# Two key tiles per TensorE step in attention, a seventh tile in GpSimd's sums, interleaved operand planes, and a bisection turned onto the partitions

## The diff under test

- Attention, TensorE: a step now holds two key tiles: the scores of the two next tiles with four maxima matmuls between them, then the value groups of two tiles in a row. The denominators follow the first pair's values directly. The transposition of the maxima moves behind the second maxima matmul of the next head, and the banks of the maxima swap there.
- Attention, GpSimd adds seven tiles (six additions, 0 to 6); the eighth goes to TensorE as it is, and VectorE's sum is gone. VectorE's reciprocal is cut into two halves that stand between maxima reductions, after the sixth and the eighth of the segment.
- Operand planes: the planes of one width row lie on neighbouring partitions, so a head has seven loads and not nine; the key's planes are stored in a rotated order.
- Capacity: the selected probabilities are transposed and sent by eight DMAs so that 16 partitions hold one expert; a bisection step is one comparison with an accumulated count, a matmul with a 0/1 matrix `own` that sums an expert's 16 partitions, and three operations on one column, one of them next to the matmul.

```diff
...
-                        for s, dram in ((0, q3), (1, k3)):
-                            store(g, part, plane, ready, sent, s, dram)
+                        store(g, part, plane, ready, sent, 0, q3)
+                        store(g, (part + 1) % 3, plane, ready, sent, 1, k3)
...
-MAX_PLAN = (0, 3, 0, 3, 3, 3, 3, 1)
-POOL_SUMS = (1, 2, 4, 5, 6)
+TURN = 2
+POOL_SUMS = (1, 2, 3, 4, 5, 6)
...
+            def parts(dram, which):
+                return dram[which, bass.ds(u, 1)].rearrange("a o d t -> (o d) a t")
...
+                sp.dma_start(qa[s][i * 64:(i + 1) * 64, :], parts(q3, slice(i, i + 1)).broadcast_to([DH0, 2, T])).then_inc(operands_in[s], 16)
+                sp.dma_start(ka[s][i * 64:(i + 1) * 64, :], parts(k3, slice(1, 3))).then_inc(operands_in[s], 16)
+            sp.dma_start(qb[s][0:2 * DH0, :], parts(q3, slice(0, 3, 2))).then_inc(operands_in[s], 16)
+            sp.dma_start(kb[s][0:2 * DH0, :], parts(k3, slice(0, 2))).then_inc(operands_in[s], 16)
...
+        def max_bank(s, n):
+
+            return p_m[(s + n + (n >= TURN)) % 2]
+
         def max_half(pe, r, s, n):
 
             u = r * SLOTS + s
+            first = isinstance(u, int) and u == 0
             if n == 0:
                 pe.wait_ge(operands_in[s], (r + 1) * LOADS * 16)
+            if n == TURN:
+                pe.wait_ge(max_read, u * 2 * KT + TURN)
+            elif n == TURN + 1 and not first:
                 pe.wait_ge(max_parts, ONE + u)
-            if n >= 2:
+            elif n > TURN or not first:
                 pe.wait_ge(max_read, u * 2 * KT + n - 1)
-            nc.tensor.matmul(p_m[n % 2][:, :], qa[s][:, (n // 2) * P:(n // 2 + 1) * P],
+            nc.tensor.matmul(max_bank(s, n)[:, :], qa[s][:, (n // 2) * P:(n // 2 + 1) * P],
                              ka[s][:, (n % 2) * HALF:(n % 2 + 1) * HALF], start=True, stop=True).then_inc(max_scores, 1)
 
         def max_turn(pe, r, s):
 
-            pe.wait_ge(max_row, ONE + r * SLOTS + s + 1)
-            nc.tensor.transpose(p_m[0][0:KT, 0:P], rowmax[:, :], c["ident"][:, :]).then_inc(max_T, 1)
+            u = r * SLOTS + s
+            pe.wait_ge(max_row, u + 1)
+            if exists(r, s, 1):
+                pe.wait_ge(max_read, (u + 1) * 2 * KT + TURN - 1)
+            nc.tensor.transpose(turn_bank(s)[0:KT, 0:P], rowmax[:, :], c["ident"][:, :]).then_inc(max_T, 1)
+
+        def turn_bank(s):
...
+            return p_m[(s + 1 + TURN) % 2]
...
             spread(pe, s, 1, c["ones"][:, 0:DH0], sum_p[s % 2], False, False)
-            spread(pe, s, 1, c["ones"][:, 0:DH0], sum_v[s % 2], False, True).then_inc(den_d, 1)
-
-        def key_tile(pe, r, s, k):
-            halves = list(range(sum(MAX_PLAN[:k]), sum(MAX_PLAN[:k + 1]))) if exists(r, s, 2) else []
-            nxt = (r, s, k + 1) if k + 1 < KT else (*after(r, s), 0)
-            for h in range(2):
-                if exists(*nxt[:2]):
-                    score(pe, *nxt, h)
-                if halves:
-                    max_half(pe, *after(r, s, 2), halves.pop(0))
-            if k == 0 and exists(r, s, 1):
-                max_turn(pe, *after(r, s))
-            values(pe, r, s, k)
-            for n in halves:
-                max_half(pe, *after(r, s, 2), n)
+            spread(pe, s, 1, c["ones"][:, 0:DH0], probs[KT - 1], False, True).then_inc(den_d, 1)
...
+        def key_tiles(pe, r, s, k):
+            n = 2 * k
+            for i in (k + 2, k + 3):
+                nxt = (r, s, i) if i < KT else (*after(r, s), i - KT)
+                for h in range(2):
+                    if exists(*nxt[:2]):
+                        score(pe, *nxt, h)
+                    if n == TURN and exists(r, s, 1):
+                        max_turn(pe, *after(r, s))
+                    if exists(r, s, 2):
+                        max_half(pe, *after(r, s, 2), n)
+                    n += 1
+            for i in (k, k + 1):
+                values(pe, r, s, i)
...
         def rest_of_head(pe, r, s):
 
-            for k in range(2, KT):
-                key_tile(pe, r, s, k)
+            for k in range(2, KT, 2):
+                key_tiles(pe, r, s, k)
             if exists(r, s, 1):
-                for k in range(2):
-                    key_tile(pe, *after(r, s), k)
+                key_tiles(pe, *after(r, s), 0)
             denominators(pe, r, s)
...
-                        if k in (3, 7):
-                            act.wait_ge(sum_v_d, SV0 + u)
+                        if k == KT - 1:
+                            act.wait_ge(den_d, DEN0 + u)
...
+        def invert(dve, r, s, half):
...
+            cols = slice(half * Q // 2, (half + 1) * Q // 2)
+            if half == 0:
+                dve.wait_ge(den_d, DEN0 + u + 1)
+                dve.wait_ge(o_d, O0 + u)
+            nc.vector.reciprocal(inv[:, cols], p_o[s % 2][:, 1, cols]).then_inc(inv_d, 1)
...
+            def segment(r, s, last=None):
+
+                ahead, coming = after(r, s, 2), after(r, s)
+                if exists(*coming):
+                    row_maxima(dve, *coming)
+                for n in range(2 * KT):
+                    if n == TURN and exists(*coming):
+                        split_maxima(dve, *coming)
+                    if exists(*ahead):
+                        half_max(dve, *ahead, n)
+                    if last is not None and n in (5, 7):
+                        invert(dve, *last, n // 2 - 2)
+                    if last is not None and n == 9:
+                        normalise(dve, *last)
...
+            pe.wait_ge(hot_d, 1)
+            for b in range(E1 // 2):
+                mm = nc.tensor.transpose(p_turned[:, b, :], p_of[:, 2 * b:2 * b + 2, :].rearrange("p e t -> p (e t)"), c["ident"][:, :])
+            mm.then_inc(pturned_d, 1)
+            pe.wait_ge(own_d, OWN)
+            for k in range(BITS):
+                pe.wait_ge(tried, k + 1)
+                nc.tensor.matmul(p_count[:, 0:1], own[:, :], part[:, :], start=True, stop=True).then_inc(total_d, 1)
+            pe.wait_ge(level_d, 1)
...
+            nc.vector.tensor_tensor(p_of[:, :, :], HOT[:, :, :], BESTP[:, :].unsqueeze(1).broadcast_to(ET), ALU.mult).then_inc(hot_d, 1)
+            step(nc.vector.tensor_scalar(equal[:, :, :], HOT[:, :, :], -1.0, None, ALU.add))
...
+            dve.wait_ge(pturned_d, 1)
+            nc.vector.tensor_copy(turned[:, :, :], p_turned[:, :, :]).then_inc(turned_d, 1)
+            step(nc.vector.tensor_tensor(p_of[:, :, :], p_of[:, :, :], equal[:, :, :], ALU.add))
+            apart(dve, probs_in, E1 * 16, passed)
+            for k in range(BITS):
+                bit = 2.0 ** -(k + 1)
+                nc.vector.tensor_scalar(above[:, :], probs[:, :], trial[:, :], None, ALU.is_ge, ALU.add, accum_out=part[:, :]).then_inc(tried, 1)
+                step(nc.vector.tensor_scalar(base[:, :], trial[:, :], -0.5 * bit if k + 1 < BITS else -bit, None, ALU.add))
+                dve.wait_ge(total_d, k + 1)
+                step(nc.vector.tensor_scalar(rise[:, :], p_count[:, 0:1], float(CAP1), bit, ALU.is_ge, ALU.mult))
+                step(nc.vector.tensor_tensor(trial[:, :], base[:, :], rise[:, :], ALU.add))
+            dve.wait_ge(own_d, OWN)
+            nc.vector.tensor_scalar(level[:, :], first_of[:, :], trial[:, :], None, ALU.mult).then_inc(level_d, 1)
+            dve.wait_ge(total_d, BITS + 1)
+            step(nc.vector.tensor_copy(level[:, :], p_count[:, 0:E1]))
...
+            sp.wait_ge(turned_d, 1)
+            for e in range(E1):
+                rows = turned[(e % 2) * TILES:(e % 2 + 1) * TILES, e // 2, :]
+                sp.dma_start(probs[e * SPLIT:(e + 1) * SPLIT, :].rearrange("g (t p) -> g t p", p=P), rows).then_inc(probs_in, 16)
...
```

More of the change, by code:

```diff
@@ L370, in attend @@
         sum_p = [sb(f"sum_p{i}", [P, T]) for i in range(2)]
-        sum_v = [sb(f"sum_v{i}", [P, T]) for i in range(2)]
-        halfmax, rowmax = sb("halfmax", [P, 2, KT]), sb("rowmax", [P, KT])
+        halfmax, rowmax = [sb(f"halfmax{i}", [P, 2, KT]) for i in range(2)], sb("rowmax", [P, KT])
         max_hi, max_lo = (sb(n, [KT, P], BF16) for n in ("max_hi", "max_lo"))
@@ L382, in attend @@
         (ones_d, max_scores, max_read, max_row, max_T, max_parts, max_hi_d, max_in, scores,
-         probs_d, pv_d, sum_p_d, sum_v_d, den_d, inv_d, o_d, passed) = (
+         probs_d, pv_d, sum_p_d, den_d, inv_d, o_d, passed) = (
             sem(f"{n}") for n in ("ones", "max_scores", "max_read", "max_row", "max_T",
                                      "max_parts", "max_hi_d", "max_in", "scores", "probs", "pv",
-                                     "sum_p", "sum_v", "den", "inv", "o", "passed"))
-        PV0, O0, DEN0, SP0, SV0, ONE = SLOTS * KT, 3, 3, len(POOL_SUMS) + 1, 2, 1
-        LOADS, LAST = 9, UNITS // SLOTS - 1
+                                     "sum_p", "den", "inv", "o", "passed"))
+        PV0, O0, DEN0, SP0, ONE = SLOTS * KT, 3, 3, len(POOL_SUMS) + 1, 1
+        LOADS, LAST = 7, UNITS // SLOTS - 1
         block = ctx.enter_context(nc.Block())
```

(134 more changed lines are left out.)

## What the kernel has to compute

```python
# attention, 8 sequences x 8 heads = 64 heads of 1024 keys, head width 32
scores = jnp.einsum('bqhd,bkhd->bhqk', q, k) * scale
attn = jax.nn.softmax(scores, axis=-1)
out = jnp.einsum('bhqk,bkhd->bqhd', attn, v)
...
# router with capacity: T = 8192 tokens, E = 8 experts, capacity 1280
order = jnp.lexsort((-top1_prob, top1_idx))
pos_in_group = jnp.arange(T) - start[sorted_e]
keep_sorted = pos_in_group < capacity
keep = jnp.zeros((T,), bool).at[order].set(keep_sorted)
return jnp.where(keep, top1_idx, 0).astype(jnp.int32)
```

## The kernel as it stood

| | us |
|---|---|
| time of the profiled execution | 2597.67 |
| its span | 2595.9 |
| TensorE busy (78% of the span) | 2020.2 |
| VectorE busy (69%) | 1793.1 |
| GpSimd busy (58%) | 1517.6 |
| ScalarE busy (40%) | 1044.5 |
| of 1087.2 us of attention (246.9 to 1334.1): TensorE / VectorE / GpSimd / ScalarE busy | 1066.7 / 904.5 / 740.5 / 530.4 |
| of 76.4 us of bisection (2204.4 to 2280.8): VectorE / TensorE busy | 53.0 / 16.1 |

### One profiled run, no edit

The page is one execution under the profiler, slowest core; times in us unless marked ns, Lnnn a source line. Parts: engine busy times, 40 slices in busy tenths (PEclk is TensorE's granted clock), DMA queues, the critical chain, the costliest instruction groups (busy, mean ns, idle before and its releaser), DMA issues. The chain is left out here.

```text
span 2595.9 us, 49294 instructions
## 1 busy us (share of the span) xinstructions
PE 2020.2 (78%) x12582; PEld 1018.9 (39%) x12582; DVE 1793.1 (69%) x4359; ACT 1044.5 (40%) x1646; POOL 1517.6 (58%) x1114
## 2 busy tenths in 40 slices
PE   7957999999999999999976639947767775210993
PEld 3422333333333333333335538834444443100993
DVE  7845888888888888888848854428888787630222
ACT  4522444444444444444434415523444443010441
POOL 3433666666666666666647753358888873035452
PEclk9877999999999999999986659978999887555996
DMA  6753212211221122112112323310000000011776
GB/s 194 247 174 116 61 55 63 63 59 58 64 62 58 59 64 61 56 62 63 53 49 98 120 88 126 126 55 22 19 19 20 19 17 7 10 40 61 220 225 193
DMA packets 182752, 209.55 MB, mean 81 GB/s; under 512 B 28560, under 2 KB 140688, under 8 KB 182672
## 3 DMA queue, kind: packets, MB, share of 16 engines
q1 hardware_dynamic: 160416, 177.36, 22.0%
q0 software_dynamic: 12800, 26.27, 3.0%
q10 hardware_dynamic: 9456, 5.11, 0.6%
HBM read 128.37 MB, written 80.00 MB: 80 GB/s over the span
## 5 line engine op out<-in xcount | busy, mean ns | idle before, releaser
L592 DVE TENSOR_REDUCE halfmax<-p_m 128x1 f32<-128x512 f32 x1024 | 680.6, 691 | 160.8 <-PE p_m L484 156.7
L584 ACT ACTIVATE probs<-p_s 128x1024 f32<-128x1024 f32 x512 | 522.3, 1023 | 544.9 <-PE p_s L502 544.1
L473 POOL TENSOR_TENSOR sum_p<-sum_p,probs 128x1024 f32<-128x1024 f32 x256 | 604.1, 2360 | 153.8 <-ACT probs L584 138.9
L484 PE MATMUL p_m<-ka,qa 128*128 128x512 bf16 x1024 | 399.3, 390 | 34.3 <-DMA vh<-v 29.9
L501 PE MATMUL p_s<-qa,ka 128*128 128x512 bf16 x1024 | 392.0, 383 | 13.7 <-DMA qb<-max_lo 13.7
L502 PE MATMUL p_s<-qb,kb 66*128 66x512 bf16 x1024 | 391.3, 382 | 0.0
L509 PE MATMUL p_o<-probs,vh 128*32 128x256 f32 x4096 | 327.6, 392 | 14.9 <-ACT probs L584 14.9
L473 POOL TENSOR_TENSOR sum_p<-probs 128x1024 f32<-128x1024 f32 x64 | 151.0, 2359 | 251.9 <-ACT probs L584 251.9
L1462 PE MATMUL ln_p_cum<-ln_kv,c_tri 128*128 128x512 f32 (+1 forms) x384 | 168.1, 581 | 54.8 <-POOL ln_kv L1406 54.7
L484 PEld LDWEIGHTS p_m<-ka,qa 128*128 128x128 bf16 x1024 | 99.4, 97 | 283.1 <-DVE halfmax L592 181.0
L1132 ACT ACTIVATE e_h<-e_p_h,e_w 128x256 f32<-128x256 f32 x316 | 126.1, 473 | 175.8 <-PE e_p_h L1111 175.6
(11 more groups left out here) (266 smaller groups left out, 3139.6 us busy)
## 6 DMA issues: line engine op xcount, KB each, us to landing
e_w<-in_weights SPq DMA_DIRECT2D x40, 514.0 KB
qa<-q SPq DMA_DIRECT2D x128, 128.0 KB
ka<-k SPq DMA_DIRECT2D x128, 128.0 KB
e_xb<-xs SPq DMA_DIRECT2D x78, 128.0 KB
ys<-e_y SPq DMA_DIRECT2D x78, 128.0 KB, 1.9
v<-pj_v SPq DMA_DIRECT2D x8, 1024.0 KB, 5.0
qb<-q SPq DMA_DIRECT2D x128, 64.0 KB
kb<-k SPq DMA_DIRECT2D x128, 64.0 KB
```

Source lines behind the costliest of these rows:

```text
L473: nc.gpsimd.tensor_tensor(sum_p[s % 2][:, :], (sum_p[s % 2] if n else probs[0])[:, :], probs[k][:, :], ALU.add).then_inc(sum_p_d, 1)
L484: nc.tensor.matmul(p_m[n % 2][:, :], qa[s][:, (n // 2) * P:(n // 2 + 1) * P], ka[s][:, (n % 2) * HALF:(n % 2 + 1) * HALF], start=True, sto ...
L584: nc.scalar.activation(probs[k][:, :], p_s[k % 2][:, :], ACT.Exp, scale=SCALE).then_inc(probs_d, 1)
L592: nc.vector.reduce_max(halfmax[:, n % 2, n // 2:n // 2 + 1], p_m[n % 2][:, :], AX.X).then_inc(max_read, 1)
```

## Forecast, written ahead of the run

The prediction took TensorE to set the pace in attention. From 2605 us it took 26 for the heads and 18 for the bisection and added 3 for the last heads: 2564, likeliest put at 2562 us, range 2530 to 2588.

## Measured

Change in run time: -3.7%.

The changed kernel took 2506.62 us (median of four runs, 2504.46 to 2509.85) against 2603.25 us: a ratio of 0.9634, 95% interval 0.9615 to 0.9653. One of the four runs before took 4977.18 us, for a reason that nothing here shows; without it the median before is 2601.28 us and the gain 95 us.

A forecast was written before the change was run, and what follows sets the result against it.

The forecast's parts named there:

- the turn: Attention, transposition of the maxima: it can cost 0.3 us of waiting a head.
- TensorE sets the pace, and each join of two value groups saves 0.22 us: Attention: TensorE is busy for a whole head's period; five joins fewer a head take 1.1 us off its work.
- VectorE and the turn give back 0.7 of the 1.1 us a head: Attention: waits for VectorE and the maxima's transposition return 0.7 us, leaving 0.4 us a head, 26 us over 64 heads.
- the wait behind the halves of the reciprocal: Attention: around the two reciprocal halves VectorE falls up to 0.8 us behind TensorE's bursts of maxima.
- The interleaved loads are off the path: Attention's operand loads: the seven interleaved loads of a head change nothing in the time.
- Bisection 18 us: Capacity stage: about 1.85 us a step, 25 us saved over 27 steps, less some 7 us: 18 us saved.
- end of the stage 3 us: Last heads of attention: GpSimd's sixth addition lengthens them by about 3 us.
- the 7 us put down without a row: Capacity stage: estimated cost of the transposes, the copy and eight loads, some 7 us.

## Looking back

### Why the prediction was wrong

The kernel became 97 us faster, 2603.25 to 2506.62 us; 2562 us were forecast, 2530 at the lowest. The main cause is that a head of attention takes 16.37 us instead of 17.27 us, 57.9 us over the stage, and most of it comes from value groups of TensorE (the f32 matmuls of a tile of probabilities) that stand side by side: with the groups apart again and all else as changed, a head took 17.02 us and the kernel 2545.95 us, 39 us more. Next to it stand 21.3 us of an earlier start, by the shape of the operand loads, and 19.1 us of the bisection.

Two steps of the forecast failed. It put the new operand loads at nothing, and they were worth about 29 us: 21.3 us at the start and 8 us over the heads. It let VectorE and the transposition of the maxima (the turn) give back 0.7 of 1.1 us a head, and about 0.3 us came back, which is 24 us over the stage. Either miss alone would have left the time inside the range (2562 less 29 or less 24 us, an estimate); the two together did not.

- **TensorE sets the pace, and each join of two value groups saves 0.22 us: right.** Between bf16 matmuls one group costs 0.66 us in the trace before, two cost 1.09 us and four 1.96 us in the trace after. In the length of a head a join was worth a little less: four of them 0.65 us. The Trainium skill, "TensorEngine Tiling (Array Packing)", section "Key Properties", says that changing the tiling mode drains the engine; value matmuls use 128x32 tiles and the bf16 ones 128x128, and the trace shows such a cost where the two alternate, 0.22 us for the pair of changes. The data type changes with the tile shape here, and no run parts the two.
- **VectorE and the turn give back 0.7 of the 1.1 us a head: too large, the first step that failed.** The forecast had a head 0.4 us shorter, 26 us over the stage; it became 0.90 us shorter, 57.9 us. With the interleaved planes alone the head of the kernel before fell from 17.27 to 17.14 us; with all of the change but four of the joins it was 17.02 us, and with all of it 16.37 us. Taken in this order, 0.13 us belong to the loads and 0.77 us to the rest, of which the four joins are 0.65 us; of the 1.1 us about 0.3 came back. The term that was mis-sized is the wait behind the halves of the reciprocal. The forecast put each reduction there at 0.69 us; two that found their scores ready took 1.13 us from start to start, and TensorE then waited 0.2 us where up to 0.8 us had been reckoned. The turn cost 0.24 us, where 0.3 had been reckoned. That VectorE's load was not the limit in the old order is shown from the other side: the kernel before with GpSimd's seventh tile alone took 2603.61 us against 2601.36 us.
- **The interleaved loads are off the path: wrong, the second step that failed.** At the start four heads' loads stood in SyncE's queue for 44.5 us, and the first head's maxima behind them; interleaved they took 17.7 us. With the interleaved planes alone the kernel before took 2569.41 us, 31 us less. The forecast gave no row for this term. In the steady heads it is nearly right, since TensorE's weight loads waited for those transfers only 5.8 us in all; but from the end of the projections to the first exponential, where TensorE was busy for 19 us of 60 (160 to 220 us), the transfers ahead in the queue decided: with the interleaved planes alone the first exponential came 20.6 us earlier.
- **In the changed order the old loads would have been the limit.** With the planes stacked again the changed kernel took 2770.03 us: a head 20.10 us, in one head 15.6 us from its first load to its use and 4.3 us until the next load is issued, since in the new order the next load stands in the queue behind maxima that wait for this use. A smaller part, some 30 us by estimate, is TensorE's granted clock, 0.92 of full speed there against 1.00. So the parts of the change do not add: the planes are worth 31 us in the kernel before and 263 us in the changed one.
- **It is the shape and not the number of loads.** With nine interleaved loads a head the kernel took 2505.47 us, as with seven. From 170 to 190 us the stacked loads kept the 16 DMA engines 24% busy at 79 GB/s, the interleaved ones 61% at 184 GB/s. The Trainium skill, "DMA: Bandwidth & Descriptors", section "Rules for kernel authors", says that an outermost dimension of c below 16, such as a leading broadcast of c copies, confines a transfer to at most c engines; the old wide loads had two planes outermost, the new ones 32 rows or more. The measured shares go the same way; they mix wide, narrow and value loads, and no view here shows single DMA engines, so on how many a load ran is not shown.
- **Bisection 18 us, end of the stage 3 us: right.** They measured 19.1 us and 3.5 us in the traces; a step took 1.89 us against a forecast of 1.85 us, and the 7 us put down without a row for transposes, copy and loads came to about 5 us (27 steps of 0.90 us less 19.1 us).

The traces' parts sum to 94.8 us, against 97 us between the runs. The fifth join, the seventh sum, the cut reciprocal and the moved turn are worth 0.12 us a head together (17.14 less 17.02 us); how they divide it was not tried.

### What to carry to other kernels

Count how often a matmul stream changes between tile shapes, and put like groups side by side: here each avoided pair of changes was worth 0.22 us on the engine that set the pace, and four of them 0.65 us in the length of a head. Before a queue's transfers are called hidden, look at the stage's start, and at the round from one load to the next under the new order: loads that kept a head of 17.3 us waiting only 0.1 us made one of 20.1 us in the order that runs at 16.4 us with better ones. Try the dimension with many rows outermost in a DMA's access pattern: here it took the loads of the start from 79 to 184 GB/s.

### What the runs showed of the hardware beyond expectation

The operand loads of the start ran at 79 GB/s stacked and at 184 GB/s interleaved. With nine loads a head both times, over 172 to 187 us, it was 80 GB/s with the wide loads stacked and 184 GB/s with them interleaved, so the order of their dimensions does it. In the run in which TensorE waited 3.1 to 3.5 us for loads in some heads, its bf16 matmuls right behind these waits took 0.60 to 0.63 us instead of 0.38, and its granted clock over the stage was 0.92. A reduction of 128x512 f32 from PSUM had a mean of 681 ns and a least of 626 ns in the changed kernel, and two that found their inputs ready started a third instruction 1.13 us after the first, where 1.38 us had been reckoned.
